# Heads in different row and column groups in the first attention, and one function table in the router's loop

**Profile.** The page is one execution under the profiler, slowest core; times in us unless marked ns, Lnnn a source line. Parts: engine busy times, 40 slices in busy tenths (PEclk is TensorE's granted clock), DMA queues, the critical chain, the costliest instruction groups (busy, mean ns, idle before and its releaser), DMA issues. The chain is left out here.

```text
span 4911.6 us, 176146 instructions
## 1 busy us (share of the span) xinstructions
PE 4324.2 (88%) x69458; PEld 3033.4 (62%) x69459; DVE 3368.4 (69%) x7024; ACT 2512.7 (51%) x5545; POOL 1965.2 (40%) x2045
## 2 busy tenths in 40 slices
PE   8999964967799988999889998999989998899986
PEld 5777742655466655666556665666656666566663
DVE  3555534167688857888578885888758887688866
ACT  4555543312466635666356663666536665366642
POOL 0000000010566625666166661666526665266641
PEclk9999976979899999999999999999989999999998
DMA  1000000300433303333033330333213332133311
GB/s 38 4 5 4 2 1 20 93 7 0 101 67 67 67 27 72 67 67 67 19 73 68 68 65 24 76 68 68 58 37 70 67 67 51 46 70 67 67 42 35
DMA packets 453921, 243.53 MB, mean 50 GB/s; under 512 B 41158, under 2 KB 447892, under 8 KB 452116
## 3 DMA queue, kind: packets, MB, share of 16 engines
q1 hardware_dynamic: 453140, 232.66, 21.2%
HBM read 35.40 MB, written 4.19 MB: 8 GB/s over the span
## 5 line engine op out<-in xcount | busy, mean ns | idle before, releaser
L1949 POOL TENSOR_TENSOR n_pre<-n_tt 128x512 f32<-128x512 f32 x768 | 971.2, 1275 | 893.5 <-DVE n_tt L2446 893.5
L2446 DVE TENSOR_TENSOR n_tt<-n_pp,n_rot 128x1024 f32<-128x1024 f32 x768 | 921.8, 1220 | 378.9 <-ACT n_sq L2295 378.9
L1963 POOL TENSOR_TENSOR n_pre<-n_pre,n_rn 128x512 f32<-128x512 f32 x768 | 776.6, 1042 | 276.3 <-ACT n_rn L2303 276.3
L2044 PE MATMUL n_pp<-n_wqkv,n_xT 128*128 128x512 f32 x1536 | 787.6, 614 | 10.9 <-ACT n_xT L2290 10.1
L2295 ACT ACTIVATE n_sq<-n_pp 128x512 f32<-128x512 f32 x768 | 459.1, 598 | 588.0 <-PE n_pp L2044 577.6
L2453 DVE TENSOR_REDUCE n_ss<-n_sq 128x8 f32<-128x512 f32 x768 | 518.4, 675 | 0.0
L2315 ACT COPY n_qkT<-n_pp 128x512 f32<-128x512 f32 x768 | 436.5, 594 | 136.7 <-PE n_pp L2060 136.6
L2060 PE MATMUL n_pp<-ident,n_pre 128*128 128x128 f32 x3072 | 436.1, 275 | 19.3 <-POOL n_pre L1963 14.3
L2074 PE MATMUL n_pp<-n_wo,n_OT 128*128 128x128 f32 x3072 | 402.1, 285 | 57.9 <-ACT n_OT L2321 57.9
L2060 PEld LDWEIGHTS n_pp<-ident,n_pre 128*128 128x128 f32 x3072 | 363.5, 143 | 130.4 <-issue 126.7
L2074 PEld LDWEIGHTS n_pp<-n_wo,n_OT 128*128 128x128 f32 x3072 | 365.1, 195 | 102.4 <-ACT n_OT L2321 101.8
(11 more groups left out here) (260 smaller groups left out, 7438.4 us busy)
## 6 DMA issues: line engine op xcount, KB each, us to landing
n_V<-n_Vn SPq DMA_DIRECT2D x768, 128.0 KB, 2.6
n_Vx<-n_Vn SPq DMA_DIRECT2D x384, 128.0 KB, 2.5
n_Vx<-n_Vn SPq DMA_DIRECT2D x576, 64.0 KB, 2.2
n_wqkv<-in_L_ffn_Wqkv SPq DMA_DIRECT2D x6, 1536.0 KB, 6.8
e_w<-in_L_ffn_w SPq DMA_DIRECT2D x32, 256.0 KB, 3.0
m_Y<-e_ye SPq DMA_DIRECT2D x64, 64.0 KB, 2.0
n_wo<-in_L_ffn_Wo SPq DMA_DIRECT2D x6, 512.0 KB, 7.2
a_xs<-in_L_attn_x SPq DMA_DIRECT2D x16, 128.0 KB, 2.1
```

Source lines behind the costliest of these rows:

```text
L1949: nc.gpsimd.tensor_tensor(d, s[0], s[1][:, :, ::-1, :], ALU.add).then_inc(s_add, 1)
L1963: nc.gpsimd.tensor_tensor(d, d, bcast(rn[:, j, t, 8 * half:8 * half + 8], 2, D), ALU.mult).then_inc(s_kn, 1)
L2044: nc.tensor.matmul(pp[:, c % 2, :], xT[:, j * P:(j + 1) * P], wqkv[:, t * I + 512 * half:t * I + 512 * half + 512], start=True, stop=True) ...
L2446: nc.vector.tensor_tensor(tt[:, c % 4, :, :].rearrange("p s (h d) -> p s h d", d=D), bcast(pp[:, c % 2, :].rearrange("p (h d) -> p h d", d ...
```

**Timings so far.**

| what | value |
| --- | --- |
| time, median of 3 runs (range) | 4915.28 us (4913.58 to 4918.22) |
| the profiled execution's own time | 4913.37 us |
| its span | 4911.6 us |
| mean granted TensorE clock | 0.952 |
| busy over the span | PE 88%, DVE 69%, ACT 51%, POOL 40% |
| 60 to 300 us (240 us): PE, DVE, ACT, POOL busy | 240.00, 125.02, 130.98, 3.60 us, PE clock 1.00 |
| 300 to 540 us (240 us): the same | 240.00, 129.15, 130.91, 4.79 us, PE clock 1.00 |
| 660 to 760 us (100 us): the same | 38.46, 27.49, 42.16, 7.04 us, PE clock 0.53 |
| the last network's multiply on GpSimd (L1963), 128x512 | 1042 ns |

**Reference program.**

```python
def attention(x):                       # 16 heads of 8 dims, causal, 256 tokens
    q, k, v = x @ Wq_eff, x @ Wk_eff, x @ Wv_eff      # rope on half of q, k
    att = softmax(where(causal, q @ k.T / sqrt(8), -inf))
    return (att @ v).reshape(t, 128) @ Wc

def ffn(x):                             # expert choice, 16 experts, 32 tokens each
    t = gate_logits / exp(log_temp)     # (sequence, expert, token)
    for _ in range(6):
        t = t - logsumexp(t, axis=-2)
        t = t - logsumexp(t, axis=-1)
    gates, idx = top_k(exp(t), 32)
    h = gelu(x[idx] @ w1 + b1)
    return scatter_add(gates * (h @ w2 + b2))

x = layernorm(x + attention(x)); x = layernorm(x + ffn(x))
x = layernorm(x + lookback_attention(x)); x = layernorm(x + local_network(x))  # six layers inside
```

**Change tried.** In the first attention a slot's two heads now lie in different row groups (scores, into two of three score banks) and different column groups (weighting). V is laid out so that a head's 8 columns stand at its own place in a block of 32 with zeros around them: four heads add up in one column group, and the output comes out transposed and packed. The weights are divided by their sums before they are transposed, in a new step on GpSimd, with the reciprocals made slot by slot on VectorE; the raw copy, the turn back, the division of the output and its second turn are gone. The weights' transposition and weighting come one slot later, E has 8 buffers, and projection and the q/k turns share one bank. In the router a function table that holds both Exp and Ln is loaded once ahead of the loop; the experts load the Gelu table ahead of theirs.

```diff
+    PAIRS = [(0, 5), (1, 4), (2, 7), (3, 6), (8, 13), (9, 12), (10, 15), (11, 14)]
+
     def heads(n):
-        hp = n // 2
-        return (hp % 4 + 4 * (2 * (hp // 4)), hp % 4 + 4 * (2 * (hp // 4) + 1))
-
-
-    EXP_LAG, TURN_LAG, WEIGH_LAG = 1, 3, 5
-    COPY_O, NORM_O = (14, 21), (15, 22)
-    TURN_O, MULTIPLY_O, ADD_O, WRITE_X, END = 23, 24, 25, 26, 27
-    TURN_X, PROJECT, TURN_QK = 3, (10, 11), (13, 14)
+
+        return PAIRS[n // 2]
+
+    def score_bank(u, n, m):
+
+        return (2 * n + m + 2 * u) % 3
+
+    EXP_LAG, INVERT_LAG, NORM_LAG, TURN_LAG, WEIGH_LAG = 1, 2, 2, 4, 6
+    COPY_O, MULTIPLY_O, ADD_O, RSTD_X, WRITE_X, END = 22, 23, 24, 25, 26, 27
+    TURN_X, PROJECT, TURN_QK = 2, (6, 8), (10, 11, 12, 13)
...
-        V = sb("V", [P, 2, NT, H, 32])
+        V = sb("V", [P, 2, NT, G, 160])
         S = sb("S", [P, 4, 2, T])
-        E = sb("E", [P, 4, 2, T])
+        E = sb("E", [P, 8, 2, T])
         ET = sb("ET", [P, 4, 4, P])
-        nm = sb("nm", [P, 2, NT, H])
-        rs = sb("rs", [P, 2, NT, H])
-        ri = sb("ri", [P, NT, H])
...
-        pp = ps("pp", [P, 2, 512])
-        pS = ps("pS", [P, 2, 512])
+        pp = ps("pp", [P, 512])
+        pS = ps("pS", [P, 3, 512])
...
+            def norm(b, u, n):
+                j = n % 2
+                pool.wait_ge(s_ri, NU * b + n + 1)
+                e = E[:, n % 8, :, 0:(j + 1) * P]
+                nc.gpsimd.tensor_tensor(e, e, bcast(ri[:, u, n, :], 2, (j + 1) * P), ALU.mult).then_inc(s_norm, 1)
...
             def scores(b, u, n):
                 j = n % 2
                 if n == 0:
                     pe.wait_ge(s_qkT, 4 * b + 4)
-                ge(pe, s_Sm, NU * b + n - 1)
+                ge(pe, s_Sm, 2 * NU * b + (2 * n - 1 if n or u else 0))
                 for m, h in enumerate(heads(n)):
                     r, g = 32 * (h % 4), h // 4
-                    last = nc.tensor.matmul(pS[:, n % 2, m * T:m * T + (j + 1) * P],
+                    last = nc.tensor.matmul(pS[:, score_bank(u, n, m), 0:(j + 1) * P],
                                             qkT[r:r + 32, u, 0, g, j * P:(j + 1) * P],
                                             qkT[r:r + 32, u, 1, g, 0:(j + 1) * P], start=True, stop=True)
                 last.then_inc(s_S, 1)
...
             def turn_weights(b, u, n):
                 j = n % 2
-                pe.wait_ge(s_E, NU * b + n + 1)
+                pe.wait_ge(s_norm, NU * b + n + 1)
...
-                half = n // 8
-                if n % 8 == 0:
-                    ge(pe, s_Oc, 2 * b + half - 1)
-                for m, h in enumerate(heads(n)):
-                    r = 32 * (h % 4)
-                    for c in range(j + 1):
-                        last = nc.tensor.matmul(pO[r:r + 32, half, m * T + j * P:m * T + (j + 1) * P],
-                                                V[:, u, c, h, :], ET[:, n % 4, m * (j + 1) + c, :],
-                                                start=(c == 0), stop=(c == j))
+                    ge(pe, s_z, b - 1)
+                for c in range(j + 1):
+                    for m, h in enumerate(heads(n)):
+                        g, x = h // 4, h % 4
+                        last = nc.tensor.matmul(pO[32 * g:32 * g + 32, u, j * P:(j + 1) * P],
+                                                V[:, u, c, g, 32 * x:32 * x + 32], ET[:, n % 4, m * (j + 1) + c, :],
+                                                start=n in (0, NU // 2), stop=True, skip_group_check=True)
                 last.then_inc(s_PV, 1)
...
-            def turn_back(b, half, turned_x, turned_qk):
-
-                pe.wait_ge(s_Oc, 2 * b + half + 1)
-                if turned_x:
-                    pe.wait_ge(s_xT, b + 3)
-                if turned_qk:
-                    pe.wait_ge(s_qkT, 4 * b + 8)
-                ge(pe, s_z, b)
-                ge(pe, s_On, 2 * b + half)
-                for j in range(NT):
-                    for g in range(2):
-                        last = nc.tensor.transpose(pp[:, 0, (2 * j + g) * P:(2 * j + g + 1) * P],
-                                                   OR[:, half, g * T + j * P:g * T + (j + 1) * P], ident[:, :])
-                last.then_inc(s_OB, 1)
-
-            def turn_output(b):
-                pe.wait_ge(s_On, 2 * b + 2)
-                ge(pe, s_OT, b)
-                for j in range(NT):
-                    last = nc.tensor.transpose(pp[:, 1, j * P:(j + 1) * P], On[:, j, :], ident[:, :])
-                last.then_inc(s_OTp, 1)
...
-            def copy_raw(b, half):
-                act.wait_ge(s_PV, NU * b + 8 * half + 8)
-                ge(act, s_OB, 2 * b + half - 1)
-                nc.scalar.copy(OR[:, half, :], pO[:, half, :]).then_inc(s_Oc, 1)
-
-            def copy_output(b):
-                act.wait_ge(s_OTp, b + 1)
+            def copy_output(b, u):
+                act.wait_ge(s_PV, NU * b + NU)
                 ge(act, s_y, b)
-                nc.scalar.copy(OT[:, :], pp[:, 1, 0:T]).then_inc(s_OT, 1)
+                nc.scalar.copy(OT[:, :], pO[:, u, 0:T]).then_inc(s_OT, 1)
...
-                nc.vector.tensor_copy(V[:, u, j, :, 0:D], pp[:, 1 - j, 2 * C:3 * C].rearrange(
-                    "p (h d) -> p h d", d=D)).then_inc(s_V, 1)
+                nc.vector.tensor_copy(V[:, u, j, :, :].rearrange("p g (x e) -> p g x e", e=40)[:, :, :, 0:D],
+                                      pp[:, 2 * C:3 * C].rearrange("p (g x d) -> p g x d", x=4, d=D)
+                                      ).then_inc(s_V, 1)
...
                 ge(dve, s_E, NU * b + n - 3)
                 dve.wait_ge(s_S, NU * b + n + 1)
                 held(dve, s_held)
-                for m, h in enumerate(heads(n)):
-
-                    last = nc.vector.tensor_tensor_reduce(
-                        out=S[:, n % 4, m, 0:(j + 1) * P], in0=pS[:, n % 2, m * T:m * T + (j + 1) * P],
+                for m in range(2):
+
+                    nc.vector.tensor_tensor_reduce(
+                        out=S[:, n % 4, m, 0:(j + 1) * P], in0=pS[:, score_bank(u, n, m), 0:(j + 1) * P],
                         in1=causal[:, (1 - j) * P:T], scale=-SCALE, scalar=HUGE, op0=ALU.add, op1=ALU.min,
-                        accum_out=nm[:, u, j, h:h + 1])
-                last.then_inc(s_Sm, 1)
+                        accum_out=nm[:, u, n, m:m + 1]).then_inc(s_Sm, 1)
+
+            def invert(b, u, n):
+                ge(dve, s_norm, NU * (b - 1))
+                dve.wait_ge(s_E, NU * b + n + 1)
+                nc.vector.reciprocal(ri[:, u, n, :], rs[:, u, n, :]).then_inc(s_ri, 1)
...
-            def norm_output(b, u, half):
-                h = slice(8 * half, 8 * half + 8)
-                dve.wait_ge(s_E, NU * b + 8 * half + 8)
-                ge(dve, s_On, 2 * b + half)
-                nc.vector.reciprocal(ri[:, :, h], rs[:, u, :, h]).then_inc(s_ri, 1)
-                dve.wait_ge(s_ri, 2 * b + half + 1)
-                dve.wait_ge(s_OB, 2 * b + half + 1)
-                ge(dve, s_OTp, b)
-                nc.vector.tensor_tensor(
-                    On[:, :, 64 * half:64 * half + 64].rearrange("p j (h d) -> p j h d", d=D),
-                    pp[:, 0, :].rearrange("p (j h e) -> p j h e", j=NT, e=32)[:, :, :, 0:D],
-                    bcast(ri[:, :, h], 3, D), ALU.mult).then_inc(s_On, 1)
...
+            nc.scalar.preload_act_table_set("natural_log_exp_and_others")
...
+            nc.scalar.preload_act_table(ACT.Gelu_apprx_tanh)
             with act.Fori(0, EX // 2) as i:
                 for u in range(2):
```

More of the change, by code:

```diff
@@ L194, in l0_attention @@
         qkT = sb("qkT", [P, 2, 2, G, T])
-        V = sb("V", [P, 2, NT, H, 32])
+        V = sb("V", [P, 2, NT, G, 160])
         S = sb("S", [P, 4, 2, T])
-        E = sb("E", [P, 4, 2, T])
+        E = sb("E", [P, 8, 2, T])
         ET = sb("ET", [P, 4, 4, P])
-        nm = sb("nm", [P, 2, NT, H])
-        rs = sb("rs", [P, 2, NT, H])
-        ri = sb("ri", [P, NT, H])
-        OR = sb("OR", [P, 2, 2 * T])
-        On = sb("On", [P, NT, H * D])
+        nm = sb("nm", [P, 2, NU, 2])
+        rs = sb("rs", [P, 2, NU, 2])
+        ri = sb("ri", [P, 2, NU, 2])
         OT = sb("OT", [P, T])
@@ L296, in tail, with one @@
                 nc.gpsimd.tensor_tensor(rstd[:, :], mv[:, :, 1], neghalf[:, 0:NT], ALU.pow).then_inc(s_rstd, 1)
-            with pool.Fori(0, NB) as b:
-                tail(b)
+            def norm(b, u, n):
[3 more added lines that the diff above has]
+                nc.gpsimd.tensor_tensor(e, e, bcast(ri[:, u, n, :], 2, (j + 1) * P), ALU.mult).then_inc(s_norm, 1)
+            def one(b, u, nxt):
+                for n in range(NU if nxt else END):
+                    for unit in lagged(b, u, n, NORM_LAG, NU):
+                        norm(*unit)
+                    for ob, _ in ends(b, u, n, RSTD_X):
+                        tail(ob)
+            passes(pool, one)
         @block.tensor
@@ L319, in _ @@
                                  start=True, stop=True).then_inc(s_we, 1)
```

(91 more changed lines are left out.)

16 lines of the change are left out of this document (5 added, 11 removed).

**Predicted.** The prediction took TensorE to bound the first attention; from 4915 us it took off 145 for the attention, 10 for the router and 3 for the experts, giving 4757 us, range 4700 to 4835.

**After the run.** Change in run time: -3.1%.

The changed kernel takes 4757.4 us, the median of 4 runs (4745.73 to 4778.75), against 4914.43 us (4907.42 to 4918.22) for the kernel before: a ratio of 0.9687, 95% interval 0.9651 to 0.9723, so 157 us less. The profiled execution took 4745.73 us, the fastest of the four. The runs of the changed kernel lie further apart than those of the kernel before (33 us against 11); what goes with it is told at the end.

The account below looks back on a forecast made before the run.

Parts of the forecast that it names:

- That TensorE bounds the attention: First attention: TensorE busy for all 240 us between 60 and 300 us, VectorE for 125, ScalarE for 131.
- matmuls in different groups overlap: First attention: a slot's two heads run at once in scores and weighting, so 454 us could become 227.
- The strongest way to the other side: First attention: no overlap, slots wait 0.5 us for VectorE; it loses about 100 us, kernel about 5000; slower given 0.04.
- The size: First attention: the whole stage, some 600 us, falls to 455 us, 145 less.
- 130 us from overlap: First attention, scores and weighting: gain from two heads at once, less the cost of switches between matmul groups, 130 us.
- 21 or more from the turns that go: First attention: turning the output back, 21.0 us, goes, and with it the output's second turn.
- the 37.5 of the forecast: First attention before the change: 37.5 us a sequence, some 600 us for the stage.
- That the three engines hold each other up: First attention: a score bank is retaken one slot after use; TensorE wants about 440 us, the stage takes 455.
- The router, 10 us: Router: 24 table loads go, some of them hidden while VectorE worked; about 10 us gained.
- The experts, 3 us: Experts: eight table loads go, mostly under TensorE's work; perhaps 3 us gained.

**Why the prediction was right, and where it missed.**

The main cause is that two heads' matmuls now run at the same time on TensorE, in the scores and in the weighting of V. A kernel with all the rest of the new structure, but with both heads of a slot in the same row and column group, took 4885.85 us, 25.3 less than the 4911.19 of the kernel before in the runs taken with it; the changed kernel took 4757.4, 157 less than its own 4914.43. In the first attention, from the start to its last layer-norm statistics, overlap accounts for 138.6 us of the 145.0 gained. With only the scores overlapping, a sequence took 32.8 us, with only the weighting 33.0, against 37.5 with neither and 28.35 with both: the two parts are worth 4.7 and 4.5 us and add up.

- **That TensorE bounds the attention, and that matmuls in different groups overlap**, was right. It was read from a busy share of 100% with VectorE and ScalarE a little over half busy, and from the last network, where 128 small matmuls took 1.46 us. From start to start the large scores fell from 1.06 to 0.64 us and the large weighting from 0.99 to 0.56, 1.7 times faster, not twice. The Trainium skill ("TensorEngine Tiling (Array Packing)", section Theoretical Speedup) gives up to 4 times for a dimension of 32 or less; an estimate from it, half of that for two at once in place of four, is at most twice as fast, and the trace agrees, with 1.7. The strongest way to the other side, that two such heads do not overlap, VectorE's first maximum holds every slot by 0.5 us and the kernel takes 5000 us, did not come: where the overlap was taken away the kernel still beat the one before, and TensorE waited for nothing in mid-stage.
- **The size, 130 us from overlap and 21 or more from the turns that go, less waits: 145 in all**, came out at 145.0, but by other terms. A sequence before the change took 38.5 us, not the 37.5 of the forecast. Overlap was under-sized: it is worth 9.15 us a sequence, 146 over sixteen, and 138.6 at the stage's end, waits included. The removal of the turns was over-sized: the kernel without overlap was 1.0 us a sequence faster than before and only 6.4 us at the stage's end, since the stage also starts 6 us later. Together that is 10.15 us a sequence, 162 in all; of the 17 us between this and 145.0 the later start takes 6 and three falls of the clock 4.5, and the rest was not taken apart.
- **That the three engines hold each other up** was too broad. TensorE waits in one place a sequence, 1.11 us, where VectorE has the addition, the layer-norm statistics and the rope in one slot and the score banks give only one slot of slack. With the reciprocals (2.6 us a sequence on VectorE) and the multiplications on GpSimd (13 us) taken out a sequence still took 28.2 us. VectorE and ScalarE were busy for 71% and 67% of the stretch from 60 to 490 us, not just below the limit. So neither VectorE's sum of work nor GpSimd holds the stage at full clock. TensorE's own steps do, and this pile of work on VectorE adds its wait: the trace has the wait right behind it in each of these kernels, but no run took the pile away. Moving the rope one slot later didn't: the wait moved along and became 1.28 to 1.40 us.
- **The router, 10 us**, was 12.7. That two of four loads were hidden behind VectorE and that the other two showed in part was the right reading: an iteration went from 11.66 to 9.84 us, 10.9 in six. What was left out is the load ahead of the exponential after the loop (1.28 us, on the path). With only the two table loads put ahead of the loops of the kernel before, the router took 12.5 us less and the kernel 4901.5 us, against 4911.19. In the trace of the kernel before a load takes 1283 ns and ScalarE is idle for 0.1 us in all ahead of each six of them, and 24 loads and the last one gave back 12.7 us together, about half a microsecond each. The Trainium skill ("ScalarE: Activation LUTs", What ACT_TABLE_LOAD costs) gives 1283 ns for a load and about 1380 for a drain; the trace agrees on the load and shows no drain, so here the measurement decides.
- **The experts, 3 us**, were nothing: from the gather's first matmul to the scatter's first statistics 172.2 us before and 173.2 after, 173.8 with the tables alone. ScalarE's eight loads, 10.3 us, all stood in its idle time.
- **The median fell on the forecast, 4757.** Two misses of opposite sign helped: 2.7 us too little for the router, 3 too much for the experts. With the two mis-sized terms of the attention, which also made up for each other, an agreement to the microsecond is luck; the runs alone lie 33 us apart.
- **What the prediction left out is the clock.** It took TensorE's 2.4 GHz for granted, which the kernel before held in the attention from 61 us on. The changed kernel reaches it some 20 us later, and falls to half of it for a few microseconds in three of fifteen sequences, each 1.5 us longer.

**What to carry to other kernels.**

Where narrow matmuls fill TensorE, pair those that sit in different row groups or different column groups (the scores here also went into different banks; one bank for both was not tried), and judge by the step from start to start, not by the mean duration. A function table's load costs only where ScalarE is what the others wait for; read the idle time of the activation behind it before counting it. When an engine has been made faster and the stage is nearly balanced, look for the slot in which another engine's once-per-item work piles up: it costs its wait, and then what the clock does after it.

**What the runs showed that was not expected.**

The granted clock falls after some of the short waits of TensorE, and what follows can be far larger than the wait. In the changed kernel, around one of the 1.12 us waits:

```profile
134.45 0.49 PE L368 MATMUL a_pS<-a_qkT 32*128 32x128 f32 x4 [1.12 <-DVE a_nm L528]
...
136.72 1.12 PE L357 MATMUL a_pp<-ident,a_pad 128*128 128x128 f32 x4
...
138.61 1.07 PE L392 MATMUL a_pO<-a_ET,a_V 128*32 128x128 f32 x8
```

Busy times by stretch around it (PE busy first, the granted clock third from the end):

```profile
134.00:136.00 2.00, 1.55 (x14) 1.08 (x14) 1.90 (x11) 0.43 (x1) 1.10 (x2) 1.00 0.00 0
136.00:138.00 2.00, 2.00 (x12) 1.59 (x11) 1.17 (x6) 1.54 (x7) 1.18 (x2) 0.63 0.02 4
138.00:140.00 2.00, 2.00 (x16) 1.23 (x14) 1.35 (x6) 1.23 (x5) 1.04 (x1) 0.51 0.01 4
140.00:142.00 2.00, 2.00 (x19) 1.18 (x17) 0.59 (x5) 1.12 (x4) 0.61 (x1) 1.00 0.03 8
```

The same matmuls take 1.12 and 1.07 us in place of 0.66 and 0.63 for some 3 us. Of the same wait in fifteen sequences only three had this; with a wait of 1.3 to 1.4 us (the rope one slot later) more than half had it, and once the clock stayed down so long that a sequence took 37.6 us; with 0.68 us (the weighting's overlap alone) it came once and lasted 50 us, 23 us lost; with waits of about 2 us (no division by the sums) eight sequences took 2.0 to 9.6 us more, the waits among them. Two kernels in which TensorE waits for nothing that long in mid-stage, the one without any overlap and the one with the scores' overlap alone (0.48 us at most), held 1.00 from 80 us at the latest to the end of the stage. So overlap by itself doesn't bring the clock down. Their runs lie within 8 and 14 us, those of the kernels with falls within 16 (the rope later), 30, 31 and 33 (the changed kernel). A wider spread seems to go with the falls; one profile of each kernel can't show it. The Trainium skill ("TensorE: Matmul & The Clock Gate", section A second HAM failure mode: psum-queue depth-cycling) describes, for another kernel, a clock that swings between its two levels because TensorE often idles briefly between groups of matmuls; this trace agrees on the swing, between 0.50 and 1.00, though its waits come once a sequence.

The start of the stage shows the same. The four transposes of a large slot take 1.11 us at half clock and 0.66 at full; the last slow ones come at 58 us in the kernel before, 80 in the changed one, 71 without overlap, 96 with the rope later and 122 without the division. The profile's clock column already says 1.00 at 60 us in the changed kernel, so there only the durations tell:

```profile
60.82 1.11 PE L379 MATMUL a_pT<-ident,a_E 128*128 128x128 f32 x4
...
491.35 0.66 PE L379 MATMUL a_pT<-ident,a_E 128*128 128x128 f32 x4
```

Some 40 us more at half clock at the start are thus part of what the kernel without the division lost.

The other surprise is the run without the division: it leaves work out and is 58 us slower than the changed kernel. Less work on an engine that is not the limit moved the others' timing, and the clock charged for it. That the clock fell at those places is in the trace; why a given wait brings it down and the next doesn't, these runs don't settle.
